# The scores of an attention step issued one head ahead of its transposed scores

### What does this kernel compute?

```python
scores = jnp.einsum('bhqd,bhkd->bhqk', Q, K) / scale        # 16 heads of 16
scores = jnp.where(causal[None, None], -1000000000.0, scores)
...
scores = scores * head_gates[:, :, None, None]
attn = jax.nn.softmax(scores, axis=-1)
out = jnp.einsum('bhqk,bhkd->bhqd', attn, V)
out = out.transpose(0, 2, 1, 3).reshape(b, l, d)
return out @ wo.T + bo
```

### What was edited?

TensorE issues the scores of head 0 first; then come, for each head, its transposed scores and the scores of the next head. The product with the values still follows the last head of each group, and now stands behind the first scores of the next group. VectorE takes the maxima in the same order: five heads before the first copy of a product, four before each of the next two, three after them. The whole diff:

```diff
-                if s or t:
-                    for j in range(HG - 1):
-                        if s:
-                            for g in range(GH):
-                                maxima(k, par, GH * j + g)
-                        if t:
-                            sums_out(j)
-                if s:
-                    for g in range(GH):
-                        maxima(k, par, GH * (HG - 1) + g)
+                for j in range(HG):
+                    if s:
+                        for h in range(GH * j + min(j, 1), min(GH * j + GH + 1, HEADS)):
+                            maxima(k, par, h)
+                    if t and j < HG - 1:
+                        sums_out(j)
                 if s:
                     dve.wait_ge(smax, H3 * k + 3)
                     wait(dve, mt_ps, k - 1)
...
                 pe.sem_inc(heads_on, 1)
+                if s:
+                    scores(k, par, 0)
                 for j in range(HG):
-
-                    for g in range(GH):
+                    for h in range(GH * j, GH * j + GH):
                         if t:
-                            weights(k, par, GH * j + g)
-                        if s:
-                            scores(k, par, GH * j + g)
+                            weights(k, par, h)
+                        if s and h + 1 < HEADS:
+                            scores(k, par, h + 1)
                     if t:
                         sums(k, par, j)
```

### What does the profiler show before the change?

One profiled execution on the slowest core, in us unless ns is written; L12 is line 12 of the kernel. 1 busy time (PEld: TensorE's weight loads), 2 busy tenths in 40 slices (PEclk: granted clock), 3 DMA queues, 4 the chain that ended last, 5 costly groups with the idle time before them and its releaser, 6 DMA issues. The chain is left out here.

```text
span 2756.2 us, 38461 instructions
## 1 busy us (share of the span) xinstructions
PE 2451.9 (89%) x14146; PEld 1559.5 (57%) x14146; DVE 1474.8 (54%) x3735; ACT 948.8 (34%) x1630; POOL 873.2 (32%) x909
## 2 busy tenths in 40 slices
PE   6898989659999995669999999999997758999998
PEld 3444444436666763336666666666654645666675
DVE  5999999722222225446777666776662452222221
ACT  4565566401101010205555455554444550110100
POOL 2566767721111111224233342333311261111111
PEclk9999999769999998869999999999999658999999
DMA  9000100123233224185666656666540742322321
GB/s 272 16 32 35 36 32 32 48 102 134 94 108 119 95 95 140 63 130 93 122 111 109 116 105 119 109 111 106 102 77 25 274 156 72 126 96 99 121 93 51
DMA packets 224167, 274.24 MB, mean 99 GB/s; under 512 B 20679, under 2 KB 203717, under 8 KB 224018
## 3 DMA queue, kind: packets, MB, share of 16 engines
q1 hardware_dynamic: 206790, 236.21, 35.9%
q0 software_dynamic: 12592, 33.26, 3.3%
q10 hardware_dynamic: 4636, 2.79, 0.4%
HBM read 180.04 MB, written 92.67 MB: 99 GB/s over the span
## 5 line engine op out<-in xcount | busy, mean ns | idle before, releaser
L1959 DVE TENSOR_REDUCE b_mneg<-b_p_s 128x1 f32<-128x512 f32 (+3 forms) x1024 | 416.3, 481 | 58.9 <-PE b_p_s L2131 58.9
L1833 ACT ACTIVATE b_pt<-b_p_t 128x512 f32<-128x512 f32 (+1 forms) x512 | 340.0, 703 | 255.6 <-PE b_p_t L2143 255.6
L2130 PE MATMUL b_p_s<-b_ks,b_qs 96*128 96x512 bf16 (+3 forms) x1024 | 240.4, 310 | 24.5 <-DMA b_ks<-parts 23.5
L2142 PE MATMUL b_p_t<-b_qs,b_ks 99*128 99x512 bf16 (+3 forms) x1024 | 232.9, 302 | 7.9 <-ACT b_pt L1833 7.1
L1017 PE MATMUL m_p_h<-m_xeT,m_w 128*128 128x512 f32 x512 | 224.3, 596 | 4.9 <-DMA m_w<-in_L_ffn_w 4.9
L1026 PE MATMUL m_p_y<-m_w,m_hT 128*128 128x256 f32 x1024 | 225.0, 380 | 1.6 <-issue 1.0
L1468 PE MATMUL n_p_y<-n_w,n_hT 128*128 128x256 f32 x1024 | 225.0, 380 | 1.5 <-issue 0.8
L1459 PE MATMUL n_p_h<-n_xeT,n_w 128*128 128x512 f32 x512 | 224.6, 597 | 0.9 <-DVE n_xeT L1353 0.9
L1026 PEld LDWEIGHTS m_p_y<-m_w,m_hT 128*128 128x128 f32 x1024 | 193.2, 190 | 31.0 <-issue 5.4
L1468 PEld LDWEIGHTS n_p_y<-n_w,n_hT 128*128 128x128 f32 x1024 | 193.2, 190 | 30.9 <-issue 5.2
L1178 POOL DMA_INDIRECT out_x<-n_ye,n_dest x64 | 63.0, 985 | 409.8 <-DVE n_ye L1368 403.1
(11 more groups left out here) (389 smaller groups left out, 4451.0 us busy)
## 6 DMA issues: line engine op xcount, KB each, us to landing
m_w<-in_L_ffn_w SPq DMA_DIRECT2D x32, 1024.0 KB, 8.5
n_w<-in_L_ffn_w SPq DMA_DIRECT2D x32, 1024.0 KB, 8.4
parts<-b_qp SPq DMA_DIRECT2D x16, 1536.0 KB, 6.0
b_qs<-parts SPq DMA_DIRECT2D x192, 128.0 KB, 4.7
b_ks<-parts SPq DMA_DIRECT2D x192, 128.0 KB, 7.3
rows<-a_zero SPq DMA_DIRECT2D x16, 520.0 KB, 11.6
m_xe<-rows SPq DMA_DIRECT2D x16, 520.0 KB
n_xe<-rows SPq DMA_DIRECT2D x16, 520.0 KB, 3.6
```

The lines of the kernel that those rows point to most:

```text
L1833: nc.scalar.activation(pt[:, g, lo:hi], p_t[:, :, :].rearrange("p a n -> p (a n)")[:, lo:hi], ACT.Exp).then_inc(exp_ev, 1)
L1959: red = lambda i, src: V.tensor_reduce(to(i), src, AX.X, ALU.max, negate=True)
L2130: mm(p_s[:, m, lo:hi], query(i), keys(i), start=True, stop=False, skip_group_check=True)
L2142: mm(p_t[:, bank, lo:lo + SEQ - j * P], key(j), queries(j), start=True, stop=False, skip_group_check=True)
```

### How long did it take before?

| what | before |
| --- | --- |
| time, median of 3 runs | 2759.05 us (2758.36 to 2762.66) |
| profiled execution: own time, span | 2757.93 us, 2756.2 us |
| TensorE matmul (PE) busy | 2451.9 us, 89% of the span |
| TensorE weight load (PEld) busy | 1559.5 us, 57% |
| VectorE (DVE) busy | 1474.8 us, 54% |
| ScalarE (ACT) busy | 948.8 us, 34% |
| GpSimd (POOL) busy | 873.2 us, 32% |
| mean granted TensorE clock | 0.937 |

### What did the forecast say?

TensorE was taken to set the pace in the second attention's full steps. 15 steps at 0.78 us (11.7 us) plus about 0.1 us a step gave about 13 us more: 2772 us, range 2763 to 2779 us.

### Faster or slower?

The edit hardly moved the run time (+0.41%).

The changed kernel takes 2773.94 us, the median of 10 runs (2768.39 to 2778.25); the kernel before, in 10 runs in all, 2762.39 us (2758.36 to 2766.65). The ratio is 1.0041 with a 95% interval of 1.0033 to 1.0050: slower by about 11.5 us.

The account below looks back on a forecast made before the run.

Parts of the forecast that it names:

- only to rename the scores: Inside a step of the second attention: one block of scores still between two blocks of transposed scores, no work added.
- TensorE's order was said to run without a stop: Full steps of the second attention: TensorE sets the pace; a head's transposed scores cost 0.79 us, its scores 0.78 us.
- The block at the start: Step start: one block of scores alone ahead of the first transposed scores, 0.78 us more, 11.7 us over 15 steps.
- The missing block at the end: Step end: head 15's scores lay free inside the product's 1.94 us wait for exponentials; without them TensorE just idles.
- About 0.1 us a step: Step start: estimated addition because the first maximum now meets the end of VectorE's residual addition.
- VectorE ends its maxima sooner: Step end: maxima finish sooner without gain, since the next step's first transposes already follow the product directly.
- The strongest way to the other side: Scores' waits for VectorE: up to 31.7 us might go, giving about 2740 us; faster by over 0.2% had chance 0.07.

### Why was the prediction right?

The change was forecast to make the kernel slower by about 13 us, to 2772 us. It measured 2773.94 us, a ratio of 1.0041 to the kernel before. That the time itself was met within 2 us is in part luck: the forecast started from 2759.05 us, where the kernel before took 2762.39 us beside the changed one, and the 13 us that it added are more than the 11.5 us measured, so the two errors offset each other. The main cause: one block of scores, 0.78 us of TensorE, now stands alone at the start of each of 15 steps, and the block that disappears at the end of the step saves nothing, because the last product waits for ScalarE's exponentials.

- Inside a step the change was said only to rename the scores between two blocks of transposed scores. It holds: from the first product of a step to the second it is 9.06 us in both kernels (1538.66 to 1547.72 us before, 1543.95 to 1553.01 us after). Fourteen full steps grew by 11.81 us, 0.84 us each, and the whole 0.84 us lies ahead of the first product (6.75 us from the first matmul for the heads before, 7.59 us after). TensorE's order was said to run without a stop, by the 0.79 and 0.78 us of head 0. That is so at the start of a step only; further on the transposed scores and the scores between two heads take 1.62 us together (1617.92 to 1619.54 us before) instead of 1.57 us, with waits of the weight loads for VectorE and ScalarE. The change moved a block to the start, where head 0's price is the right one.
- The block at the start was sized at 0.78 us. With that block added to the old order, and nothing else changed, a step took 58.06 us instead of 57.27 us, 0.79 us more.
- The missing block at the end was said to give nothing back. In the changed kernel the product starts 1.94 us after the last transposed scores, as before, with 0.99 us of idling in front of it. One more block of scores put into this idle time left the step at 58.10 us. With the last exponentials kept out of the product, so that it doesn't wait for them, the new order took 57.05 us per step and the old one 57.26 us: the missing block gave back 0.80 us there, and the cost was gone.
- About 0.1 us a step was added as an estimate, for the first maximum's meeting with VectorE's residual addition. The changed kernel's step is 0.04 to 0.05 us longer than that of the old order with the added block, where the first maximum doesn't meet the addition. In the changed kernel it starts 0.54 us after its scores (1536.36 to 1536.90), right behind the addition, in the kernel before 0.47 us (1589.97 to 1590.44), and the second part of head 1's scores waits for it. There TensorE does lose 0.1 us: head 1's scores take 0.89 us (1537.93 to 1538.82) instead of 0.79 us. It regains about half of it over the next two heads, for which it takes 1.59 and 1.60 us, where it takes 1.62 us each in the old order with the added block. So the size per step was half of the estimate; that this meeting alone makes it is argued, not isolated.
- With no scores of head 15 behind the last transposed scores, VectorE ends its maxima sooner. This was said to be worth nothing, since the next step's transposes follow the product directly. They start 2.30 us behind the product's start after the change (1571.11 to 1573.41) and 2.29 us before (1623.10 to 1625.39). It was a near thing: before, VectorE's last work for them ended at 1625.32 us, 0.07 us ahead of their start. Once the product no longer waited for the exponentials, the transposes of the old order did wait for VectorE (2.53 us behind the product), those of the new order didn't (2.29 us), and the earlier end paid about 0.2 us a step.
- The strongest way to the other side, that the waits of the scores for VectorE would vanish and the time fall to about 2740 us, did not come: those waits went from 31.7 to 33.3 us. Being a head ahead at each product changes nothing for them, since TensorE's order of blocks inside a step is the old one; the scores that now stand ahead of a product are those that stood there before, with another head's number.

The profile shows the same cost once more from the other end: the product's waits for the exponentials went from 11.2 us in total to 23.0 us, 11.8 us more. This wait isn't what was made longer, though. The exponentials come when they always came after their transposed scores; the work that had filled the time moved to where nothing was waiting. The Trainium skill (Perfetto Trace Analysis, Optimization Strategies) says that where the matmul engine idles for other engines, those that block the critical path should be optimized. No run here makes ScalarE faster, but what the runs show fits it: taking the last exponentials out of what the product waits for shortened the changed kernel's step from 58.10 to 57.05 us, while more matmul work in the gap raised TensorE's busy time from 2449.2 to 2467.1 us and shortened no step. In the old order the same edit left the step at 57.26 us, since VectorE was the next to be waited for.

### What carries over to other kernels?

When two kinds of work alternate on an engine that runs them in program order, issuing one of them one item ahead changes the order only at the two ends of the loop: look there first. Work that lies inside a wait of its own engine is free as far as it fits into that wait; moved to the front of the loop, where nothing waits, it cost its full length here. Taking the wait away helps only until the next engine is waited for. An idle gap ahead of a wait says where a loss shows, not where it was made: compare the distance from producer to consumer in both traces, and if that is unchanged, look for what moved out of the gap.

### What did the runs show of the hardware?

A stretch with the same instructions took different times at different mean granted clocks: the stretch from step 17's reciprocal to that of the last step, with 314 matmul records each time, took 54.11 us at a mean granted clock of 0.91 before, 55.51 us at 0.88 after, and 56.78 us at 0.85 with the block added behind the last transposed scores, while TensorE was busy for 39.89, 41.30 and 42.56 us of them. What is left is 14.2 us in each: by these records, the whole difference is matmul time.

In the 14 full steps, where TensorE is busy nearly throughout (781.15 of 798.57 us before), the mean granted clock was 1.00, the 2.4 GHz level, in every one of these profiles. Ten of the 14 lengths agree within 0.01 to 0.02 us in each profile. Two in the middle differ by some 0.15 us to either side (57.42 and 57.11 us before, 58.26 and 57.94 us after), and the last two, where the projections of new sequences end, have lengths of their own (57.53 and 53.82 us before). The kernel before and the old order with the last exponentials kept out agree in these ten steps within 0.02 us, and so do the changed kernel and the one with the added block behind the last transposed scores. So these step lengths tell apart differences of 0.05 us where the whole kernel's runs spread over 8 to 10 us.
